# Two cross-attentions with stacked score products, and a causal mask that VectorE adds while it takes the maximum

**Profiler page.** The page is one execution under the profiler, slowest core; times in us unless marked ns, Lnnn a source line. Parts: engine busy times, 40 slices in busy tenths (PEclk is TensorE's granted clock), DMA queues, the critical chain, the costliest instruction groups (busy, mean ns, idle before and its releaser), DMA issues. The chain is left out here.

```text
span 1423.0 us, 35569 instructions
## 1 busy us (share of the span) xinstructions
PE 1272.8 (89%) x13975; PEld 1001.2 (70%) x13975; DVE 1135.9 (80%) x2068; ACT 903.0 (63%) x2071; POOL 280.4 (20%) x242
## 2 busy tenths in 40 slices
PE   1699998689899989899979999995799999999996
PEld 1477676367767767677745776764589999898995
DVE  5578877679999999999655777767698888888884
ACT  1477776248667677677635676653377777677772
POOL 2000000100000000000000000000246666666663
PEclk9899999889999999999799999996699999999999
DMA  8000000133353353433310000000977887788770
GB/s 234 16 6 9 6 2 2 41 91 77 102 154 77 101 135 77 120 105 91 100 60 17 9 6 6 2 2 10 307 220 229 246 246 230 227 247 246 226 194 25
DMA packets 172067, 152.99 MB, mean 108 GB/s; under 512 B 62589, under 2 KB 154386, under 8 KB 171906
## 3 DMA queue, kind: packets, MB, share of 16 engines
q1 hardware_dynamic: 151906, 129.51, 30.2%
q0 software_dynamic: 13936, 16.79, 6.1%
q10 hardware_dynamic: 6064, 4.46, 1.1%
HBM read 116.89 MB, written 36.70 MB: 108 GB/s over the span
## 5 line engine op out<-in xcount | busy, mean ns | idle before, releaser
L1874 POOL DMA_INDIRECT out<-m_yo,m_xg x70 | 161.4, 2306 | 131.0 <-DVE m_yo L1990 115.4
L1896 ACT ACTIVATE m_hf<-m_ps,m_bue 128x256 f32<-128x256 f32 x280 | 117.3, 471 | 105.7 <-PE m_ps L84 105.7
L1062 ACT ACTIVATE f_pr<-f_ps,f_nb 128x256 f32<-128x256 f32 x256 | 107.9, 477 | 71.2 <-DVE f_nb L1345 70.9
L82 PE MATMUL m_ps<-m_ds,m_hs 128*128 128x256 f16 x560 | 152.6, 273 | 0.3 <-DVE m_yo L1990 0.3
L84 PE MATMUL m_ps<-m_ds,m_hs 128*128 128x256 f16 x560 | 152.6, 273 | 0.0
L83 PE MATMUL m_ps<-m_ds,m_hs 128*128 128x256 f16 x560 | 152.6, 273 | 0.0
L82 PE MATMUL m_ps<-m_xt,m_us 128*128 128x256 f16 x560 | 152.6, 273 | 0.0
L84 PE MATMUL m_ps<-m_xt,m_us 128*128 128x256 f16 x560 | 152.6, 273 | 0.0
L83 PE MATMUL m_ps<-m_xt,m_us 128*128 128x256 f16 x560 | 152.6, 273 | 0.0
L480 ACT ACTIVATE x_pr<-x_ps,x_mx 128x120 f32<-128x120 f32 x512 | 143.3, 375 | 7.5 <-DVE x_mx L695 7.0
L699 DVE SCALAR_TENSOR_TENSOR x_pt<-x_ps,x_pt 120x512 f16<-120x512 f32 x128 | 88.3, 690 | 53.3 <-ACT x_pt L488 52.4
(11 more groups left out here) (373 smaller groups left out, 3863.2 us busy)
## 6 DMA issues: line engine op xcount, KB each, us to landing
m_uraw<-in_L_ffn_Wup SPq DMA_DIRECT2D x35, 1024.0 KB, 5.8
m_draw<-in_L_ffn_Wdown SPq DMA_DIRECT2D x35, 1024.0 KB, 5.7
head_values<-f_v_row SPq DMA_DIRECT2D x16, 520.0 KB, 5.0
f_vh<-head_values SPq DMA_DIRECT2D x16, 520.0 KB, 3.9
head_outputs<-f_at_row SPq DMA_DIRECT2D x16, 512.0 KB, 3.8
f_at_in_t<-head_outputs SPq DMA_DIRECT2D x16, 512.0 KB, 5.4
expert_values<-f_pv_row SPq DMA_DIRECT2D x8, 512.0 KB, 2.8
f_pv_in_t<-expert_values SPq DMA_DIRECT2D x8, 512.0 KB, 5.6
```

Of the source, the lines that this page charges most:

```text
L82: pe.matmul(out, lhs[0], rhs[0], start=(n == 0), stop=False)
L1062: ins = act.activation(pr[h % 2][:, ti, :], S(h)[:, ti, :], ACT.Exp, bias=nb[h % 2][:, ti:ti + 1])
L1874: pool.indirect_dma_start(rows_of, bass.IndirectOffsetOnAxis(xg[j % RING][:, ti, D:D + 1].bitcast(I32), 0), yo[j % 2][:, ti, :], None, bou ...
L1896: ins = act.activation(hf[:, q, m, :], U(q)[:, m, :], ACT.Gelu, bias=weights.bue[par][:, 2 * q + m:2 * q + m + 1], scale=UNSPLIT)
```

**Starting point.**

| what | value |
|---|---|
| time, median of three | 1421.59 us |
| profiled execution: its time / its span | 1424.71 us / 1423.0 us |
| busy share of the span: TensorE, VectorE, ScalarE, GpSimd | 89%, 80%, 63%, 20% |
| first cross-attention, first to last 10 us stretch with exponentials | 60 to 250 us |
| second, likewise in 40 us stretches | 760 to 960 us |
| VectorE's row maximum, 128 x 480 (L695) | 653 ns, 128 times |
| GpSimd in six 40 us stretches of these stages | 0.00 us |

**Task.**

```python
Q, K, V = project(layernorm(x)), project(ctx), project(ctx)  # 16 heads of 16, 120 keys
scores = einsum('bhqd,bhkd->bhqk', Q, K) / 4
# stage 0: where(padding, -inf, scores)
# stage 1: where(padding, -1e9, scores) + causal_mask   (256 x 120, 0 or -1e9)
attn = softmax(scores)
x = x + tanh(g) * (einsum('bhqk,bhkd->bhqd', attn, V) @ Wo + bo)
```

**Patch.** Keys and queries of a batch are split into limbs in SBUF, written to DRAM and read back as stacks: the three limb products of a pair of heads lie on 96 rows of the array, the mask on the other 32. So one product gives the scores of two heads with the padding (in the second stage the fully masked rows' value) added. In the second stage the causal mask is added by VectorE: `tensor_tensor_reduce`, one per head, writes the negated sum to SBUF and its minimum to the maximum's place, and ScalarE's exponential reads the sum from SBUF. From the second batch on GpSimd splits keys, queries and values; ScalarE normalises x; two banks serve projections and output in turn. Setup no longer makes the bfloat16 masks.

```diff
+            def stack_keys(b):
+                par = b % 2
+                sp.wait_ge(limbs_made, LIMBS * b + LIMBS_K)
+                sp.dma_start(k_d[par].rearrange("l p m k -> p l m k"), ks[par][:]).then_inc(rows_out, 16)
...
+                sp.dma_start(k_stack[par][MASK_AT:P].rearrange("p a i k -> p (a i) k"),
+                             bcast_mid(mask_rows[MASK_AT:P, b, :], H)).then_inc(k_in, 16)
+                sp.wait_ge(rows_out, 16 * (2 * b + 1))
...
+                for n, (_, kl) in enumerate(TERMS):
+                    for i in range(2):
+                        at = ROWS32 * n + DK * i
+                        sp.dma_start(k_stack[par][at:at + DK, :, i, :].rearrange("d (m r) k -> d m r k", m=C),
+                                     by_row[kl, i]).then_inc(k_in, 16)
...
+            pool.wait_ge(limbs_made, LIMBS)
+            for b in range(1, B):
+                for kind in (K_T, Q_T, V_):
+                    limbs(pool, chain, b, kind)
...
+            def normalised_x(b, ti):
+                tile = TPB * b + ti
+                act.activation(xn[b % 2][:, ti, :], s.x[:, tile, :], ACT.Identity, bias=nmr[:, tile:tile + 1],
+                               scale=s.rstd[:, tile:tile + 1]).then_inc(xn_ready, 1)
...
-            def spread_keys(b):
...
-                    ins = act.activation(pr[u % 2][:, h, :], S(u)[:, h, :], ACT.Exp, bias=mx[u % 2][:, h:h + 1])
+                    if layer == 0:
+                        ins = act.activation(pr[u % 2][:, h, :], S(u)[:, h, :], ACT.Exp, bias=mx[u % 2][:, h:h + 1])
+                    else:
+                        ins = act.activation(pr[u % 2][:, h, :], neg[u % 2][:, h, :], ACT.Exp, bias=mx[u % 2][:, h:h + 1],
+                                             scale=-1.0)
...
                 if n >= 2:
-                    pe.wait_ge(p_ready, n - 1)
+                    pe.wait_ge(p_ready if layer == 0 else s_max, n - 1)
                 ti, r = u // 4, u % 4
-                rows = slice(ROWS32 * r, ROWS32 * r + ROWS32)
-                first = True
-                if layer == 1:
-                    for limb in range(3):
-                        pe.matmul(S(u), s.ident_b[:], bcast_mid(s.causal_b[:, ti, limb, :], HG), start=first, stop=False)
-                        first = False
-                pe.matmul(S(u), s.mask_w[:, layer, :], bcast_mid(mb[par][:], HG), start=first, stop=False)
                 for m in range(C):
-                    for n, (ql, kl) in enumerate(((0, 0), (0, 1), (1, 0))):
-                        last = pe.matmul(S(u)[:, 2 * m:2 * m + 2, :], qt[par][rows, ql, m, ti * P:ti * P + P],
-                                         km[par][rows, kl, m, :, :], start=False, stop=(m == C - 1 and n == 2))
+                    pair = RG * m + r
+                    last = pe.matmul(S(u)[:, 2 * m:2 * m + 2, :], q_stack[par][:, pair, ti * P:ti * P + P],
+                                     k_stack[par][:, pair, :, :], start=True, stop=True)
                 last.then_inc(s_ready, 1)
...
-            for j in range(XA_FRONT):
-                idle_products(pe, s, ps[:, 7, :], XA_IDLE[j])
-                project(0, j)
-            pe.wait_ge(ones_set, 4)
+            for n, what in enumerate(XA_FIRST):
+                idle_products(pe, s, ps[:, 7, :], XA_IDLE[n])
+                project(what)
+            idle_products(pe, s, ps[:, 7, :], XA_IDLE_STACKS)
+            pe.wait_ge(pool_made, constants_made)
...
-                dve.tensor_reduce(mx[u % 2][:], S(u), AX_X, ALU.max, negate=True).then_inc(s_max, 1)
+                if layer == 0:
+                    dve.tensor_reduce(mx[u % 2][:], S(u), AX_X, ALU.max, negate=True).then_inc(s_max, 1)
+                    return
+                for h in range(HG):
+                    ins = dve.tensor_tensor_reduce(neg[u % 2][:, h, :], S(u)[:, h, :], s.causal[:, u // 4, :], -1.0, FAR,
+                                                   ALU.add, ALU.min, mx[u % 2][:, h:h + 1])
+                ins.then_inc(s_max, 1)
```

More of the change, by code:

```diff
@@ L275, in _ @@
             dve.tensor_scalar(s.e16[:], s.first[:].to_broadcast([P, P]), SPLIT, None, ALU.mult)
[L276 to L288, removed]
             for n in range(2):
@@ L335, in has_next, with in_batch, tensor_steps, bank_turns @@
     return within(b, 0, B - 1)
[L341 to L344, removed]
+CTX_T, XN_T, K_T, Q_T, V_, HO_T, OUT_T = "ctx", "xn", "k", "q", "v", "heads", "product"
 XA_LAG = 3
 XA_UNITS = 8
+HG = 4
 ROWS32 = 32
-HG = 4
-BACK = 2 * TPB
-XA_IDLE = (3, 5, 2, 6, 4)
+PAIRS = H // 2
+RG = P // ROWS32
+TERMS = ((0, 0), (0, 1), (1, 0))
+STACK = len(TERMS)
+MASK_AT = 96
+Q_MASK, K_MASK = 2.0 ** 15, -2.0 ** 15
+NEG_HIGH, NEG_LOW = 30496.0, 1381.0
+FAR = 3.0e38
+LIMBS_K, LIMBS_Q, LIMBS_V, LIMBS = 1, 2, 3, 3
+XA_FIRST = ((CTX_T, 0), (XN_T, 0), (K_T, 0), (Q_T, 0), (CTX_T, 1), (XN_T, 1), (V_, 0), (K_T, 1))
+XA_IDLE = (3, 3, 4, 6, 2, 2, 2, 2)
+XA_IDLE_STACKS = 16
+def in_batch(b):
+    return 0 <= b < B
+def tensor_steps(b, u):
+    steps = {0: [(Q_T, b + 1)], 1: [(OUT_T, b - 1, 0)], 2: [(V_, b + 1)], 3: [(CTX_T, b + 2), (HO_T, b - 1, 1)],
+             5: [(XN_T, b + 2), (OUT_T, b - 1, 1)], 7: [(K_T, b + 2), (HO_T, b, 0)]}.get(u, [])
+    return [step for step in steps if in_batch(step[1])]
+def bank_turns():
+    turns = list(XA_FIRST)
+    for b in range(B + 1):
+        for u in range(XA_UNITS):
+            turns += tensor_steps(b, u)
+    return {step: n for n, step in enumerate(turns)}
+def high_turns():
+    highs = [step for step in XA_FIRST if step[0] in (CTX_T, XN_T)]
+    for b in range(B + 1):
+        for u in range(XA_UNITS):
+            highs += [step for step in tensor_steps(b, u) if step[0] in (CTX_T, XN_T, HO_T)]
+    return {step: n for n, step in enumerate(highs)}
+BANK_TURN, HIGH_TURN = bank_turns(), high_turns()
 def xattn_stage(nc, a, s, layer):
@@ L361, in xattn_stage @@
         c_in = two("ctx", [SK, D])
-        m_in = two("mask", [P, SK], U8)
+        m_all = sb("mask", [P, B, SK], U8)
+        mask_rows = sb("mask_rows", [P, B, SK], F16)
         xn = two("xn", [P, TPB, D])
+        nmr = sb("nmr", [P, TILES])
         xt = two("xt", [P, 2, C, SQ], F16)
@@ L368, in xattn_stage @@
         ks = two("ks", [P, 2, C, SK], F16)
-        km = two("km", [P, 2, C, 2, SK], F16)
+        q_stack = two("q_stack", [P, PAIRS, SQ], F16)
+        k_stack = two("k_stack", [P, PAIRS, 2, SK], F16)
+        limb_q, limb_k = sb("limb_q", [P, 1]), sb("limb_k", [P, 1])
+        q_d = [nc.dram_tensor(f"{t}queries{i}", (2, P, C, SQ), F16).ap() for i in range(2)]
+        k_d = [nc.dram_tensor(f"{t}keys{i}", (2, P, C, SK), F16).ap() for i in range(2)]
         vf = two("vf", [SK, D])
         va = two("va", [SK, 2, H, DK + 1], F16)
-        mb = two("mb", [P, SK], BF16)
-        keep = two("keep", [P, SK])
-        live = two("live", [P, 1])
+        if layer == 0:
+            live = sb("live", [P, B])
+        else:
+            keep = sb("keep", [P, B, SK])
+            zeros = sb("zeros", [P, WIDE])
         mx = two("mx", [P, HG])
         pr = two("pr", [P, HG, SK])
+        neg = two("neg", [P, HG, SK]) if layer == 1 else None
         pt = two("pt", [SK, 2, HG, P], F16)
@@ L410, in xattn_stage, with freed, produced @@
         block = ctx.enter_context(nc.Block())
+        stacks_cleared = (2, 6)[layer] + 2
+        mask_rows_made = stacks_cleared + 1
+        constants_made = mask_rows_made + 2 + 4
+        zeros_made = constants_made + 2
+        def freed(what):
+            return bank_free[BANK_TURN[what] % 2], BANK_TURN[what] // 2 + 1
+        def produced(what):
+            return step_ready[BANK_TURN[what] % 2], BANK_TURN[what] // 2 + 1
         def earlier(b, u, lag, do):
@@ L421, in heads, with limbs @@
             return [8 * m + 2 * (u % 4) + i for m in range(C) for i in range(2)]
+        def limbs(eng, chain, b, kind):
+            par = b % 2
+            eng.wait_ge(*freed((kind, b)))
+            if kind == K_T:
+                if layer == 1:
+                    eng.wait_ge(masks_made, 1)
+                    chain(eng.tensor_tensor(kf[par][:], kf[par][:], bcast_mid(keep[:, b, :], C), ALU.mult))
+                if b >= 2:
+                    eng.wait_ge(rows_out, 16 * (2 * b - 3))
+                high, low, full, done = ks[par][:, 0], ks[par][:, 1], kf[par][:], LIMBS * b + LIMBS_K
+            elif kind == Q_T:
+                if b >= 2:
+                    eng.wait_ge(rows_out, 16 * (2 * b - 2))
+                high, low, full, done = qt[par][:, 0], qt[par][:, 1], qf[par][:], LIMBS * b + LIMBS_Q
+            else:
+                if b >= 2:
+                    eng.wait_ge(pv_done, XA_UNITS * (b - 1))
+                high, low = va[par][:, 0, :, 0:DK], va[par][:, 1, :, 0:DK]
+                full, done = vf[par][:].rearrange("k (h d) -> k h d", h=H), LIMBS * b + LIMBS_V
+            chain(eng.tensor_copy(high, full))
+            eng.tensor_tensor(low, full, high, ALU.subtract).then_inc(limbs_made, 1)
```

(217 more changed lines are left out.)

157 lines of the change are left out of this document (37 added, 120 removed).

**Outcome.** Change in run time: -4.4%.

The changed kernel takes 1359.42 us, the median of four runs (1354.1 to 1361.75), beside 1420.71 us for the kernel before: a ratio of 0.956 with a 95% interval of 0.953 to 0.959. Its profiled execution took 1361.75 us, its span is 1360.0 us.

A forecast was written before the change was run, and what follows sets the result against it. The prediction took TensorE to bound both cross-attentions before the change. Gains of about 40 us in the first and 33 in the second, less some 5 us later start each, net 63 us: 1358 us, range 1328 to 1396.

The forecast's parts named there:

- TensorE bounds both stages: Both cross-attentions: TensorE, busy 37.3 and 40.0 of 40 us, sets batches of about 21.3 and 24.6 us before the change.
- 17.5 us a batch in the first stage: First cross-attention: TensorE, VectorE and ScalarE all near 15 us a batch, 17.5 with waits, down from about 21.3.
- its slower part: First cross-attention: the part where batches ran slower than 21.3 us before, adding some 10 us to the gain.
- 20.5 us a batch in the second, VectorE bounding at 18.8: Second cross-attention: VectorE bounds near 18.8 us a batch, ScalarE about 16.7; 20.5 taken, a gain of 33 us.
- the price of the four sums and minima: Second cross-attention, VectorE: 0.27 to 0.35 us each, four per unit replacing one maximum, adding about 4.4 us a batch.
- Each stage starts some 5 us later: Start of each cross-attention: the first stacks' way through DRAM delays it by some 5 us.
- The rival, a lower clock of TensorE: TensorE, now with gaps, gets a clock near 0.75 or less; at half clock 1465 us; chance of slower 0.06.

**Why the prediction was right in its total, and which terms were off.**

The kernel was forecast at 1358 us and took 1359.4. The main cause is the one named: per unit of four heads TensorE lost about 0.8 us of mask and score products in the first cross-attention and 1.4 us in the second. With products of that length put back into every unit of the changed kernel, and nothing else altered, it took 1419.0 us, 0.994 of the time before; so with TensorE's time put back 3.8 of the 4.4 per cent are gone.

The gain does not hang on TensorE's time alone. With the splits of keys, queries and values given back to VectorE the changed kernel took 1390.4 us: half of the gain is had only because that work had left VectorE. With TensorE's products put back the same splits cost only 5 us (1424.3 beside 1419.0). Shorter work on the bounding engine and moved work on the next one depend on each other here; they cannot be priced separately and added. Nor is the rest of the change worth nothing: with both put back the kernel took as long as before, but its first cross-attention ended 11.8 us earlier than before and its second took 11.4 us longer, with the first exponential 13.9 us later.

Point by point:

- *TensorE bounds both stages.* It did in the second: busy 40.0 of 40 us, and with its time put back the stretch from first to last exponential was 187.0 us, against 192.5 before and 147.1 with the change. In the first it was only nearly so (37.3 of 40): with its time put back the stretch was 155.0 us, still 21 less than before. So of the 36.6 us that this stretch became shorter only 15.7 went again with TensorE's products; with the splits put back as well it was 155.5, so they are not the rest. What is (the order of the projections, ScalarE's normalisation, two banks used in turn) was not separated and stays open.
- *17.5 us a batch in the first stage.* On the average of the stretch it was 139.3 / 8 = 17.4, but most batches took 18.2, and before 22.3 where the forecast had 21.3; the gain of a batch, 4.1 us, is near the 3.8 forecast. The gain of the stage was put at 40 us; the stretch became 36.6 us shorter, as its slower part, put at 10 us, was 175.9 - 8 x 21.3 = 5.5.
- *20.5 us a batch in the second, VectorE bounding at 18.8.* This term was mis-sized: it was 147.1 / 8 = 18.4 on average (19.0 to 19.8 in most batches, before 25.1), and the stretch gained 45.4 us in place of 33. The failed step is the price of the four sums and minima: one takes 0.28 us, as forecast, but they start 0.20 us apart, so a unit takes 0.89 us, not 1.1 to 1.4. VectorE's added work is 8 x 0.24 = 1.9 us a batch, not 4.4. VectorE and ScalarE end up equally full.
- *Each stage starts some 5 us later.* Mis-sized the other way: 5.9 us in the first and 11.2 in the second; in the first a setup shorter by 3.8 us hides part of it. Twelve transfers, nine of them reads of the stacks, go through one queue, keys first, queries only after them, and in the second stage it is 14.9 us from the first of them to the first exponential; and ahead of them VectorE's first key splits took 1.86 and 2.03 us while GpSimd filled the mask rows of the query stacks, where the same two took 0.28 and 0.41 before. The stages' ends grew by 1.1 and 3.5 us, which the sum did not have.
- *The rival, a lower clock of TensorE.* It came in part. In the middle of the stages 0.96 to 1.00 was granted, in the 40 us stretches from 80 to 200 us and in the 80 from 780 to 860. In the second stage it was 0.87 in the first 40 us of exponentials and 0.92 in the last 43, where it was 1.00 before, and 0.50 after the last exponential, before 0.85; no run shows what that cost. Its price of 1465 us does not follow from its terms: 28 us a batch in place of 21.3 and 24.6 add 81 us, even without the later starts, and not 43.

The sum as it was: 36.6 + 45.4 gained, 17.1 lost at the starts, 4.6 at the ends, is 60.3 us. The two untouched stages were 4.6 us shorter and 1.8 longer, which brings 63.1 (1423.0 to 1360.0); over all runs the mixture attention's length varied from 485.5 to 494.8 us, so no cause is claimed for these. The errors of the forecast cancelled: 12 us too little from the second stage stand against 7 too little for the starts, 4.6 for the ends and 3.4 too much from the first stage, and the untouched stages gave 2.8. That the total came within 2 us is luck; the price of the sums and minima and that of the starts failed.

The mask on VectorE, for which the change is named, contributed next to nothing to the stage it is in. With the mask back on TensorE in the changed kernel the second stage took 189.9 us, beside 189.7; with it moved to VectorE in the kernel before, 220.1, beside 220.4. So of the 1.4 us that TensorE lost per unit of the second stage the 0.6 of the causal products were worth next to nothing by themselves, and what is left as the cause are the padding and score products, 0.8 us a unit in both stages; no run put back these alone. The kernel with the mask back on TensorE was 8 us slower in all (1367.7 beside 1359.4), but by ratio to the kernel before its interval overlaps that of the changed kernel (0.957 to 0.964 and 0.953 to 0.959); 3.6 of the 6.8 us between the two spans lie before the end of the first stage, whose setup has the operations for the mask's limbs back.

**What to carry to other kernels.**

After taking work from the bounding engine, ask which engine is next and whether work can leave that one too: half of this gain was had only through the second move. An operation split into several small ones on one engine is priced from start to start, not by the duration of one. And a stage's fill is priced link by link: count the transfers that one queue issues in turn, and the landings that they wait for, since here the fill took back 17 us of 82.

**What the runs showed of the hardware.**

GpSimd held up VectorE. While two casts of 2048 columns on 32 partitions ran on GpSimd from 720.53 for 4.00 us, VectorE's cast of 240 columns took 1.86 us and its subtraction 2.03; two operations of VectorE that read PSUM, at 717.84 and 718.15, took 0.39 and 0.67 us beside another operation of GpSimd (2.96 us from 717.50). In the first stage the same pair took 1.46 and 2.04 us beside GpSimd's 3.84. The Trainium skill (SBUF — State Buffer, "SBUF: two separate sides") says that VectorE and GpSimd share a pair of ports, and that a GpSimd operation and a VectorE operation that needs it (one with two inputs in SBUF against a GpSimd operation that reads SBUF, or one in a two-port mode) hold it to their end while the other waits. This trace agrees: GpSimd's two casts start at 720.5 and 722.6 and end at 724.5, and VectorE's two operations, of which the subtraction has two inputs in SBUF, end at 722.72 and 724.78, right after each of them.

The products on 32 rows of the array were not cheaper than those on 128. Six score products of 240 columns on 32 rows held TensorE for 0.71 us before (131.14 to 131.85), 0.12 each; two on 128 rows hold it for 0.21 (131.43 to 131.64, in the changed kernel with TensorE's full time put back), 0.10 each.

TensorE's granted clock did not go by its busy share alone. From 780 to 860 us it was 0.98 with 61.6 us busy in the changed kernel, 0.88 with 61.0 when VectorE made the splits, and 0.91 with 74.4 in the kernel before with VectorE's mask alone.
